# A mixture-of-experts layer whose gate reaches the product by memory transfers, with the routing of a block spread over two blocks

### Which function is being tuned?

```python
xf = x.reshape(-1, C)                       # 8192 x 128, after a layernorm
shared_out = jax.nn.silu(xf @ sw1) * (xf @ sw3) @ sw2          # hidden width 256
s = jax.nn.sigmoid(xf @ router_w.T)
_, topk_idx = jax.lax.top_k(s + router_bias, 2)
s_sel = jnp.take_along_axis(s, topk_idx, axis=1)
denom = s_sel.sum(axis=1, keepdims=True)
gates = jnp.where(denom > 1e-09, s_sel / (denom + 1e-09), 0.5)
comb = jnp.einsum('nke,nk->ne', jax.nn.one_hot(topk_idx, 8), gates)
h = jax.nn.gelu(jnp.einsum('nd,edh->neh', xf, ew1), approximate=False)   # hidden width 128
y = jnp.einsum('neh,ehd->ned', h, ew2)
out = x + shared_out + jnp.einsum('ned,ne->nd', y, comb)
```

### What does the change do?

The gate is no longer spread by TensorE. ScalarE copies the transposed gate (8 x 512) to SBUF, SyncE stores it to DRAM, and eight loads bring each row back to 128 partitions, with two sets of rows in turn. Each expert then needs one bank, not two, so four banks form a ring; the two shared units take two banks each. TensorE makes the hidden values three units ahead of the output product, and four tiles hold VectorE's results. The logits are made token-major, four times three products with the tokens as weights, straight in the shape that the exponential reads. A block's normalising, transposes and logits are now done two blocks ahead (units 7 and 9), the rest of its routing one block ahead (units 1 to 6).

```diff
+AHEAD, RING = 3, 4
...
-        ps_h, ps_a, ps_out, ps_z, ps_t = bank[0:2], bank[2:4], bank[4:6], bank[6], bank[7]
+        ps_f, ps_out, ps_z, ps_t = bank[0:RING], bank[4:6], bank[6], bank[7]
...
+        gate_rows = sb("gate_rows", [P, 2, E, W])
+        gate_scratch = nc.dram_tensor("d_gate_parts", [2, E, W], F32).ap()
...
-        gT = sb("gT", [LOW + E, 2, W], F32R)
+        gT = sb("gT", [E, W])
         hid = sb("hid", [P, 2, W])
-        prod = sb("prod", [P, 2, W])
+        prod = sb("prod", [P, RING, W])
...
-            with eng.Fori(0, NS // 2 - 1) as j:
+            with eng.Fori(0, NS // 2 - 2) as j:
                 for u in range(2):
                     body(2 * j + 1 + u, 1 - u, False, False)
-            body(NS - 1, 1, False, True)
+            for s in range(NS - 3, NS):
+                body(s, s % 2, False, s == NS - 1)
...
+        def banks(u):
+            return (ps_f[2 * u], ps_f[2 * u + 1]) if u < SC else (ps_f[(u - SC) % RING],)
...
+                def broadcast_rows(n, par):
+                    sp.wait_ge(m["gT_ready"], n + 1)
+                    sp.dma_start(gate_scratch[par], gT[:]).then_inc(m["gT_stored"], 16)
+                    sp.wait_ge(m["gT_stored"], 16 * n + 16)
+                    for e in range(E):
+                        sp.dma_start(gate_rows[:, par, e, :], gate_scratch[par, e].partition_broadcast(P)
+                                     ).then_inc(row_loaded[par][e], 16)
+                broadcast_rows(0, 0)
+                def body(s, par, first, last):
+                    if not last:
+                        broadcast_rows(s + 1, 1 - par)
+                slots(sp, body, lambda: None)
...
-                def gate_high(n, par):
+                def gate_copy(n):
                     act.wait_ge(m["gt_done"], n + 1)
-                    act.activation(gT[0:E, par, :], ps_z[0:E, :], ACT.Copy).then_inc(m["gT_hi"], 1)
+                    if since(n, 1):
+                        act.wait_ge(m["gT_stored"], 16 * n)
+                    act.activation(gT[:], ps_z[0:E, :], ACT.Copy).then_inc(m["gT_ready"], 1)
...
                 def hidden(s, u):
-                    act.wait_ge(m["first_done"], s * UNITS + u + 1)
-                    act.activation(hid[:, u % 2, :], ps_h[u % 2][:], ACT.Tanh if u < SC else ACT.Gelu,
+                    act.wait_ge(m["first_done"], unit(s, u) + 1)
+                    if since(s, 1) or u >= 2:
+                        act.wait_ge(m["prod_ready"], unit(s, u) - 1)
...
-                gate_high(0, 0)
+                gate_copy(0)
+                x_high(1, 1)
...
                 def body(s, par, first, last):
                     for u in range(UNITS):
                         hidden(s, u)
-                        if not first and u == 4:
-                            output_t(s - 1, 1 - par)
-                        if not first and u == 9:
-                            store(s - 1)
                         if not last:
                             if u == 1:
-                                x_high(s + 1, 1 - par)
+                                exps(s + 1)
+                            if u == 6:
+                                gate_copy(s + 1)
+                        if u == 9 and exists(s + 2):
+                            x_high(s + 2, par)
+                        if not first:
                             if u == 3:
-                                logits_t(s + 1)
-                            if u == 5:
-                                exps(s + 1)
-                            if u == 9:
-                                gate_high(s + 1, 1 - par)
+                                output_t(s - 1, 1 - par)
+                            if u == 8:
+                                store(s - 1)
...
-                def gate_low(n, par):
-                    dve.wait_ge(m["gT_hi"], n + 1)
-                    dve.tensor_tensor(gT[LOW:LOW + E, par, :], ps_z[0:E, :], gT[0:E, par, :].bitcast(F32), ALU.subtract
-                                      ).then_inc(m["gT_lo"], 1)
...
+                def gated(s, par, u):
+                    b, from_ = (par * UNITS + u) % RING, banks(u)
+                    dve.wait_ge(m["hid_ready"], unit(s, u) + 1)
+                    if since(s, 1) or u >= RING:
+                        dve.wait_ge(m["prod_free"], unit(s, u) + 1 - RING)
                     if u < SC:
...
-                        dve.scalar_tensor_tensor(out=prod[:, b, :], in0=prod[:, b, :], scalar=0.5, in1=ps_a[b][:],
+                        dve.scalar_tensor_tensor(out=prod[:, b, :], in0=prod[:, b, :], scalar=0.5, in1=from_[1][:],
                                                  op0=ALU.mult, op1=ALU.mult).then_inc(m["prod_ready"], 1)
                     else:
-                        dve.tensor_tensor(prod[:, b, :], hid[:, b, :], ps_a[b][:], ALU.mult).then_inc(m["prod_ready"], 1)
+                        dve.wait_ge(row_loaded[par][u - SC], 16 * (s // 2) + 16)
+                        dve.tensor_tensor(prod[:, b, :], hid[:, u % 2, :], gate_rows[:, par, u - SC, :], ALU.mult
+                                          ).then_inc(m["prod_ready"], 1)
...
                 for part in range(ROUTE_PARTS):
                     route(0, part)
                 gates(0)
-                gate_low(0, 0)
+                normalise(1)
+                x_low(1, 1)
                 def body(s, par, first, last):
                     for u in range(UNITS):
-                        gated(s, u)
+                        gated(s, par, u)
                         if not last:
-                            if u == 0:
-                                normalise(s + 1)
-                            if u == 1:
-                                x_low(s + 1, 1 - par)
-                            if 5 <= u < 5 + ROUTE_PARTS:
-                                route(s + 1, u - 5)
-                            if u == 4 + ROUTE_PARTS:
+                            if 1 <= u < 1 + ROUTE_PARTS:
+                                route(s + 1, u - 1)
+                            if u == ROUTE_PARTS:
                                 gates(s + 1)
+                        if not first and u == 6:
+                            residual(s - 1)
+                        if exists(s + 2):
+                            if u == 7:
+                                normalise(s + 2)
                             if u == 9:
-                                gate_low(s + 1, 1 - par)
-                        if not first and u == 7:
-                            residual(s - 1)
...
-                def logits_t(n, par):
+                def logits(n, par):
                     pe.wait_ge(m["xT_lo"], n + 1)
-                    product3(pe, ps_z[0:E, :], rw_h[:], rw_l[:], xT_h[:, par, :], xT_l[:, par, :], True, True
-                             ).then_inc(m["lgt_done"], 1)
-                def logits(n):
-                    for t in range(TPS):
-                        ins = pe.transpose(ps_z[:, t * E:(t + 1) * E], lgT[:, t * P:(t + 1) * P], g.ident[0:E, 0:E])
+                    for t in range(TPS):
+                        w = slice(t * P, (t + 1) * P)
+                        ins = product3(pe, ps_z[:, t * E:(t + 1) * E], xT_h[:, par, w], xT_l[:, par, w], rw_h[:], rw_l[:],
+                                       True, True)
                     ins.then_inc(m["lg_done"], 1)
...
                 def first_stage(s, par, u):
-                    b = u % 2
-                    x = (xT_h[:, par, :], xT_l[:, par, :])
+                    x, to = (xT_h[:, par, :], xT_l[:, par, :]), banks(u)
+                    freed = (-3, -1, 0, 0, 1, 1, 2, 3, 4, 5)[u]
+                    if since(s, 1) or freed >= 0:
+                        pe.wait_ge(m["prod_ready"], unit(s, freed) + 1)
                     at = at_sw1 + u * P if u < SC else at_ew1 + (u - SC) * D
-                    product3(pe, ps_h[b][:], w_h[:, at:at + P], w_l[:, at:at + P], *x, True, True)
+                    ins = product3(pe, to[0][:], w_h[:, at:at + P], w_l[:, at:at + P], *x, True, True)
                     if u < SC:
                         at = at_sw3 + u * P
-                        ins = product3(pe, ps_a[b][:], w_h[:, at:at + P], w_l[:, at:at + P], *x, True, True)
-                    else:
-                        ins = pe.matmul(ps_a[b][:], spread[:, u - SC, :], gT[:, par, :], start=True, stop=True)
+                        ins = product3(pe, to[1][:], w_h[:, at:at + P], w_l[:, at:at + P], *x, True, True)
                     ins.then_inc(m["first_done"], 1)
                 def second_stage(s, par, u):
-                    b = u % 2
+                    b = (par * UNITS + u) % RING
                     at = at_sw2 + u * D if u < SC else at_ew2 + (u - SC) * D
-                    pe.wait_ge(m["prod_ready"], s * UNITS + u + 1)
+                    pe.wait_ge(m["prod_ready"], unit(s, u) + 1)
                     pe.matmul(ps_out[par][:], w_f[:, at:at + D], prod[:, b, :], start=u == 0, stop=u == UNITS - 1
```

(171 more changed lines are left out.)

### Where does the old version spend its time?

How to read it: one execution, slowest core, us unless ns; L and a number is a source line. 1 busy time by engine, 2 the same in 40 slices (tenths; PEclk the granted TensorE clock), 3 DMA queues, 4 the chain that set the end, 5 groups by cost and what they waited for, 6 DMA issues and landing times. The chain is left out here.

```text
span 1886.7 us, 54510 instructions
## 1 busy us (share of the span) xinstructions
PE 1514.0 (80%) x20702; PEld 1191.7 (63%) x20703; DVE 1229.9 (65%) x3814; ACT 785.9 (42%) x1451; POOL 442.3 (23%) x457
## 2 busy tenths in 40 slices
PE   5899996679999447777787777777785699999998
PEld 4777775579999436666676666566674355555554
DVE  3777776546666446767686777777765655566654
ACT  3555554233333124444354444444442344444443
POOL 1345545700000253333333333224200000000000
PEclk9999997799999768878788878888887799999999
DMA  2222221452222366555454645455520100000000
GB/s 85 66 78 69 77 77 37 118 66 70 70 70 70 84 110 109 99 90 102 86 102 91 103 86 103 82 100 102 85 45 2 32 6 11 11 11 11 11 11 17
DMA packets 126846, 125.10 MB, mean 66 GB/s; under 512 B 14324, under 2 KB 97268, under 8 KB 126536
## 3 DMA queue, kind: packets, MB, share of 16 engines
q1 hardware_dynamic: 108968, 99.06, 25.6%
q0 software_dynamic: 9248, 19.25, 4.6%
q10 hardware_dynamic: 8448, 4.20, 0.8%
HBM read 79.25 MB, written 43.19 MB: 65 GB/s over the span
## 5 line engine op out<-in xcount | busy, mean ns | idle before, releaser
L2034 PE MATMUL d_bank<-d_prod,d_w_f 128*128 128x512 f32 x320 | 175.0, 629 | 10.6 <-DVE d_prod L1943 9.5
L1535 PEld LDWEIGHTS c_bank<-c_q_ops,c_k_ops 96*128 96x128 bf16 x4096 | 129.5, 99 | 62.6 <-issue 52.2
L1535 PE MATMUL c_bank<-c_q_ops,c_k_ops 96*128 96x16 bf16 x4096 | 130.9, 180 | 38.5 <-issue 38.4
L1426 DVE TENSOR_TENSOR c_att<-c_bank,c_pos 32x64 f32<-32x64 f32 x512 | 127.9, 250 | 47.4 <-PE c_bank L1616 23.6
L1814 ACT ACTIVATE d_hid<-d_bank 128x512 f32<-128x512 f32 x160 | 95.0, 594 | 146.3 <-PE d_bank L2027 127.4
L1269 ACT ACTIVATE c_sc<-c_bank 128x512 f32<-128x512 f32 x128 | 76.4, 597 | 186.0 <-PE c_bank L1544 185.8
L1946 DVE TENSOR_TENSOR d_prod<-d_hid,d_bank 128x512 f32<-128x512 f32 x128 | 87.5, 684 | 96.2 <-ACT d_hid L1814 96.2
L971 PE MATMUL e_bank<-w_w,e_hT 128*128 x1152 | 140.5, 275 | 0.2 <-DVE e_hT L928 0.2
L928 DVE TENSOR_SCALAR e_hT<-e_bank,w_b 128x256 f32<-128x256 f32 x288 | 119.3, 477 | 32.6 <-PE e_bank L48 32.6
L46 PE MATMUL d_bank<-d_xT_h,d_w_h 128*128 128x512 f32 x192 | 140.5, 732 | 0.0
L971 PEld LDWEIGHTS e_bank<-w_w,e_hT 128*128 128x128 f32 x1152 | 135.1, 192 | 0.4 <-issue 0.4
(11 more groups left out here) (353 smaller groups left out, 3706.2 us busy)
## 6 DMA issues: line engine op xcount, KB each, us to landing
c_k_ops<-c_k_parts SPq DMA_DIRECT2D x96, 256.0 KB
c_q_ops<-c_q_parts SPq DMA_DIRECT2D x96, 128.0 KB, 3.7
e_xs<-x_slots SPq DMA_DIRECT2D x72, 128.0 KB, 2.1
y_slots<-e_y SPq DMA_DIRECT2D x72, 128.0 KB, 1.8
c_k_parts<-c_k_p SPq DMA_DIRECT2D x16, 512.0 KB
a_ctx_f<-in_ctxT SPq DMA_DIRECT2D x16, 256.0 KB, 2.9
x<-in_x SPq DMA_DIRECT2D x16, 256.0 KB, 3.1
w_w<-in_w SPq DMA_DIRECT2D x16, 256.0 KB
```

Source lines behind the costliest of these rows:

```text
L1426: ins = dve.tensor_tensor(att[k * SQ:(k + 1) * SQ, bs, t], out[:, k // 2, :, t], pos[u * SQ:(u + 1) * SQ, :, k, bs].rearrange("p t b -> p ...
L1535: pe.matmul(out[:, b // 2, h, :, b % 2], k_ops[:, par, h, bb * 2 * S:(bb + 1) * 2 * S], q_ops[:, par, h, bb // 2, t0:t0 + QT, bb % 2], sta ...
L2034: pe.matmul(ps_out[par][:], w_f[:, at:at + D], prod[:, b, :], start=u == 0, stop=u == UNITS - 1).then_inc(m["prod_free"], 1)
```

### What were the times without the change?

| what | value |
| --- | --- |
| time, median of three runs (lowest, highest) | 1881.9 us (1871.88, 1885.44) |
| the profiled execution's own time | 1888.4 us |
| its span in the profile | 1886.7 us |
| TensorE busy over the whole span | 1514.0 us (80%) |
| 1600 to 1860 us: TensorE, VectorE, ScalarE busy | 254.24, 155.02, 111.70 of 260 us |
| 1600 to 1860 us: granted TensorE clock, transfers | 1.00, 11 GB/s |
| expert-major logits of one block, and their transposes, on TensorE | 0.69 and 0.34 us |
| most that transfers moved in a fortieth of the span | 118 GB/s |

### What happened to the run time?

New time over old: 0.9613, so faster.

| what | before | after |
| --- | --- | --- |
| time, median (lowest, highest), four runs each | 1881.45 us (1871.88, 1885.44) | 1809.76 us (1795.95, 1813.79) |
| ratio, 95% interval | | 0.9613 [0.9549, 0.9677] |
| span of the profiled execution | 1886.7 us | 1794.0 us |
| the changed layer in it, from its first VectorE instruction to the end | 423.6 us | 351.0 us |
| one block in the steady part, on TensorE | 24.93 us | 20.75 us |

What follows compares the result with a forecast made beforehand. TensorE was taken to bound the changed part. Per block 3.5 us (product) + 0.6 (wait) - 0.6 (logits) = 3.5 us, times 16 = 56 us, less 2 us for the first block, gave 1828 us, range 1812 to 1852 us.

Steps and rivals of the forecast that it cites:

- TensorE bounds the layer, and the product's going gives the time: Changed layer: TensorE busy 254.24 of 260 us before; dropping the gate-spreading product saves 3.5 us per block.
- The product's price, 0.44 us from its start to the next: Gate-spreading product in each of eight expert units: dropping it was to save 0.44 us each, 3.5 us per block.
- The old wait of 0.58 us would go and none would come: TensorE's only regular wait, in the second shared unit: the deeper lead removes it, 0.6 us less per block.
- Logits 0.6 us dearer per block: Logits as twelve narrow products: at most 2.3 us instead of 1.0 us; 0.6 us more taken, some loads hidden.
- The first block loses 2 us, and nothing else at the ends: First block waits for its gate rows to go through DRAM: 2 us taken off the gain.
- The transfers come in time: Gate-row loads from DRAM, 2.9 us per 256 KB, issued about half a block ahead: each there before its unit.

### Why was the prediction wrong?

The forecast was 1828 us with a range from 1812 us; the kernel takes 1809.76 us. Direction and main mechanism were right, the gain was a third larger (71.7 us, not 54 us).

The main cause of the gain is the dropped product that spread the gate, eight times per block. Its price was 0.59 us each on average (0.62 us in a unit without transposes or logits) and not its own 0.44 us. Put back into the changed kernel as 40 rows of zeros, it took 63.6 of the layer's 72.6 us away again (351.0 to 414.6 us), although TensorE's new wait for the gate, told below, is gone in that run; with the same zeros filled to 128 rows it took 16.8 us (367.8 us).

- **TensorE bounds the layer, and the product's going gives the time: right.** TensorE was busy 190.50 of 200 us after the change, at granted clock 1.00, and a block fell from 24.93 to 20.75 us.
- **The product's price, 0.44 us from its start to the next: the step that failed.** It took the distance behind the product as its whole price. With 40 rows among products of 128 rows, its weights were loaded only as it started, and so were those of the output product behind it, while 128 rows of zeros in the same place, and the output product behind them, were loaded during the product ahead. That adds 0.09 us in front (0.32 for 0.23 us) and, where an output product comes next, 0.10 us in the step behind that (0.56 for 0.46 us). Together the eight products cost 4.70 us per block and not 3.5 us, which is 19 us more in 16 blocks. Both rows to look at were already in the old timeline: the step ahead of the product against the same step in a shared unit (0.32 and 0.22 us), and the output product's step behind it and elsewhere (0.56 and 0.46 us).
- **The old wait of 0.58 us would go and none would come: wrong.** It went, and counted from start to start it had cost 0.85 us, 0.75 us in its own step and 0.10 us in the next. But TensorE now waits once per block for the next block's gate, and that costs 1.15 us, over 18 us in all, on the other side. VectorE's sum of busy time left room, but the gate is at the end of nineteen short VectorE instructions spread over four units, the last of them behind the fifth unit's product, and TensorE asks for it in its fourth unit.
- **Logits 0.6 us dearer per block: mis-sized.** The twelve narrow products follow each other every 0.11 us though each load is recorded with 191 ns, and cost 1.26 instead of 1.03 us. With the steps behind them it is 0.21 us more.
- **Together:** counted from start to start over one block of each kernel, -4.70 - 0.85 + 1.15 + 0.21 = -4.19 us, against 4.18 us measured and 3.5 us forecast; 0.68 x 16 = 11 us of the 18 us that the forecast fell short.
- **The first block loses 2 us, and nothing else at the ends: wrong.** From the layer's start to the first output product it did take longer, 25.0 instead of 21.8 us, with three units and the second block's logits made ahead of it. But no product waited for a gate row there either, and from this first output product to the last block's it took 307.8 instead of 376.5 us, 6 us more than fifteen times 4.18 us. Of these, 3.8 us lie in the first block (19.7 instead of 27.7 us, the old one with a granted clock of 0.55 from 1485 to 1490 us), and most of the rest in the last but one (18.7 instead of 24.9 us), which has no block two ahead to prepare. The last block, whose first three units' hidden values were made ahead, took 14.0 instead of 21.1 us from its first output product to its output transposes. All in all the ends gave 72.6 - 16 x 4.18 = 5.7 us where 2 us were to be lost, and these nearly 8 us are the rest of what the forecast fell short.
- **How the misses add up is luck.** With the product's price alone put right, the forecast would have been 1809 us, next to the 1809.76 us measured. But that would have been right only because the other misses cancel: the new wait costs 18 us, and the old wait's true cost, the cheaper logits and the ends give 4, 6 and 8 us.
- **The transfers come in time: right, with a wrong size.** A gate row landed after 5.5 us and not 2.9 us, but eight of them overlap, and no product waited for one.

The deeper lead and the spread routing were counted for the wait alone. With the 40-row product in place they give 9.0 us (423.6 to 414.6 us); with the product gone they give 31.4 us (382.4 to 351.0 us), because the faster units would otherwise wait for VectorE in three more places of a block, 0.9, 0.6 and 0.2 us. So neither half makes the result alone: without the product but at a lead of one unit the kernel took 1834.96 us. How the 31.4 us divide between lead, ring of banks and new places of the routing was not tried.

The Trainium skill, TensorE: Matmul & The Clock Gate, section "LDWEIGHTS (loading the stationary operand)", says that a load's time goes by its columns and not its rows; the traces agree, with 0.18 us for 40 rows and 0.19 us for 128. The same page of the Trainium skill, section "Why this matters for your kernels", says "K=32 single mm = same time as K=128". That is said of a single product, which no run here shows alone; in this stream the product of 40 rows cost 0.62 us and that of 128 rows 0.23 us, and for a stream the measurement decides.

### What carries over to other kernels?

Price an instruction that is to go by the length of a whole repeat with and without it, and not by the distance to its neighbour: what it does to the steps on both sides counts as well. If a product has fewer rows than those around it, see in the trace whether its weight load starts with the product ahead or only with its own; where it is the latter, zeros up to the full 128 rows may be the cheapest change (here 1.2% of the kernel). And when the bounding engine gets faster, look for the place where it will next meet the others, here the gate, which VectorE has not finished when TensorE asks for it.

### What did the runs show of the hardware?

A weight load of 40 rows between products of 128 rows was not made ahead, and the full-row load behind it was not either: 0.62 us for one product of 512 columns, against 0.23 us with 128 rows. Transposes of 8 rows did the same where no product of 40 rows was near: in the kernel before without its spreading product, the step ahead of them was 0.33 us and the output product's step behind them 0.57 us, against 0.22 and 0.46 us in the next unit. What in the chip holds the load back is not shown; the runs only vary the count of rows (8, 40 and 128).

Weight loads of 128 columns, each recorded with 191 ns, followed each other every 0.11 us in the narrow products: the recorded duration of a load is not its price in a row of them.

A row of 2 KB spread over 128 partitions from DRAM is a burst. Rates in 40 slices of 2.5 us each, from 1600 to 1700 us after the change:

```profile
GB/s 60 247 357 281 0 0 0 0 23 237 292 371 27 0 0 0 7 182 282 393 88 0 0 0 7 96 251 347 250 0 0 0 0 45 225 312 366 2 0 0
```

The mean over blocks is 111 GB/s, but 2 MB go through in four slices, at up to 393 GB/s, and then nothing for 7.5 to 10 us. VectorE gained nothing from reading the gate in SBUF and not in PSUM: 690 ns against 684 ns for the same product.
